# A Mamba, attention and experts kernel: four samples in the loop's body instead of two

## What was changed

`SAMPLES` goes from 2 to 4, so that `plan` orders four samples at once: the first two-sample body and 15 turns of the loop become a first four-sample body and 7 turns. In `plan`, the exponential of an attention pass now also follows the exponential of the pass before it, and a mask follows the mask before it.

```diff
-    SAMPLES = 2
+    SAMPLES = 4
...
-                    add(("aexp", p), "act", 0.115 + 0.00098 * (e - a), d + 0.6, ("score", 4 * p + 3), k and ("sum", k - 1) or None)
+                    add(("aexp", p), "act", 0.115 + 0.00098 * (e - a), d + 0.6, ("score", 4 * p + 3), k and ("sum", k - 1) or None, p and ("aexp", p - 1) or None)
                     if diags[p]:
-                        add(("mask", p), "pool", 0.46, d + 0.7, ("aexp", p))
+                        earlier_ = [o for o in range(p) if diags[o]]
+                        add(("mask", p), "pool", 0.46, d + 0.7, ("aexp", p), earlier_ and ("mask", earlier_[-1]) or None)
```

## The program it belongs to

```python
# layer 0: for each direction, over the 22 tokens of a sequence
def step(h, inp):
    dt_l, B_l, C_l, u_l = inp
    dA = jnp.exp(dt_l[:, :, None] * A)                    # 256 channels x 16 states
    h = dA * h + (dt_l * u_l)[:, :, None] * B_l[:, None, :]
    y = jnp.einsum('bds,bs->bd', h, C_l)
    return (h, y)
...
x = x + _L0_conv_ref(_gn(x), ...)                         # both directions, fused, layer norm
# layer 1
t = _to_tokens(x)
t = t + _L1_attn_ref(_ln_t(t), ...)                       # e = exp(w2 . tanh(f_i + g_j + b1) + b2), below the diagonal
t = t + _L1_ffn_ref(_ln_t(t), ...)                        # 8 experts, top 2
```

## Where the time went without the edit

| | |
|---|---|
| time, median of 3 runs | 13813.96 us (13797.54 to 13827.68) |
| the profiled execution, its own time | 13783.84 us |
| its span in the profile | 13782.1 us |
| VectorE (DVE) busy | 11830.1 us, 86% of the span |
| ScalarE (ACT) busy | 11440.1 us, 83% |
| TensorE (PE) busy | 10755.5 us, 78% |
| GpSimd (POOL) busy | 9726.7 us, 71% |
| mean granted clock of TensorE | 0.842 |

### One profiled run, no edit

One profiled execution on the slowest core, in us unless ns is written; L12 is line 12 of the kernel. 1 busy time (PEld: TensorE's weight loads), 2 busy tenths in 40 slices (PEclk: granted clock), 3 DMA queues, 4 the chain that ended last, 5 costly groups with the idle time before them and its releaser, 6 DMA issues. The chain is left out here.

```text
span 13782.1 us, 195826 instructions
## 1 busy us (share of the span) xinstructions
PE 10755.5 (78%) x60204; PEld 4764.8 (35%) x60204; DVE 11830.1 (86%) x15542; ACT 11440.1 (83%) x21393; POOL 9726.7 (71%) x6199
## 2 busy tenths in 40 slices
PE   4778877777877777877777787877777887777786
PEld 1333333333333333333333333333333333333333
DVE  7888888888888989888898888888888888888983
ACT  4888888888888888888888888888888888888886
POOL 5777777777777777777777777776777777777773
PEclk7888888888888888888888888888888888888887
DMA  4555555555555555555555555555555555555552
GB/s 139 155 156 156 155 157 160 156 157 156 158 155 157 156 157 158 159 159 156 156 163 157 156 160 152 161 157 154 160 158 157 158 155 158 159 155 159 159 158 76
DMA packets 1470477, 2133.85 MB, mean 155 GB/s; under 512 B 85556, under 2 KB 1447917, under 8 KB 1469295
## 3 DMA queue, kind: packets, MB, share of 16 engines
q1 hardware_dynamic: 1469294, 2120.00, 51.3%
HBM read 1898.05 MB, written 221.65 MB: 154 GB/s over the span
## 5 line engine op out<-in xcount | busy, mean ns | idle before, releaser
L835 POOL TENSOR_TENSOR DBU<-RR,BR 128x924 f32<-128x924 f32 (+1 forms) x3072 | 6699.8, 2186 | 3099.8 <-DVE ps L1221 2309.6
L1221 DVE TENSOR_TENSOR_SCAN ps<-ps,DBU 128x484 f32<-128x484 f32 (+1 forms) x6144 | 6717.9, 1128 | 917.5 <-ACT ps L892 519.4
L950 ACT ACTIVATE THS<-GR,FC 128x512 f32<-128x512 f32 (+6 forms) x10752 | 5758.9, 598 | 237.3 <-PE ps L1084 220.0
L892 ACT ACTIVATE ps<-RR,aneg 128x484 f32<-128x484 f32 (+1 forms) x6144 | 3803.7, 642 | 956.9 <-DVE HC L1231 747.7
L1084 PE MATMUL ps<-THS,w2b 128*32 128x512 f32 (+8 forms) x21504 | 2655.5, 568 | 1201.0 <-ACT THS L950 1019.1
L1231 DVE TENSOR_TENSOR HC<-ps,CR 128x924 f32<-128x924 f32 (+1 forms) x3072 | 3478.2, 1133 | 112.0 <-PE ps L1036 27.7
L1036 PE MATMUL ps<-HC,sel 128*32 128x484 f32 (+1 forms) x12288 | 1700.9, 676 | 424.7 <-DVE HC L1231 424.2
L1048 PE MATMUL ps<-XP,w_conv 128*128 128x462 f32 (+1 forms) x3088 | 1416.1, 602 | 60.9 <-PEq L1376 30.6
L1084 PEld LDWEIGHTS ps<-THS,w2b 128*32 128x32 f32 x21504 | 569.3, 117 | 2535.8 <-ACT THS L950 1588.0
L843 POOL TENSOR_TENSOR PR<-PR,X3T 128x1024 f32<-128x1024 f32 x352 | 831.8, 2363 | 211.5 <-DMA PR<-hand_g 209.9
L1036 PEld LDWEIGHTS ps<-HC,sel 128*32 128x32 f32 x12288 | 423.7, 125 | 1590.2 <-issue 935.4
(11 more groups left out here) (130 smaller groups left out, 10390.6 us busy)
## 6 DMA issues: line engine op xcount, KB each, us to landing
RR<-hand SPq DMA_DIRECT2D x4096, 231.0 KB
RR<-hand SPq DMA_DIRECT2D x2056, 242.0 KB
PR<-hand_g SPq DMA_DIRECT2D x352, 512.0 KB, 6.7
BR<-hand_bc SPq DMA_DIRECT2D x256, 231.0 KB
CR<-hand_bc SPq DMA_DIRECT2D x256, 231.0 KB
hand<-DT SPq DMA_DIRECT2D x128, 462.0 KB, 5.3
hand<-SP SPq DMA_DIRECT2D x128, 462.0 KB, 5.9
BR<-hand_bc SPq DMA_DIRECT2D x130, 242.0 KB
```

Of the source, the lines that this page charges most:

```text
L835: pool.tensor_tensor(DBU[:, K % 2, :, 0:w], RR[:, K // 2 % 2, 1, g % 2, 0:w].unsqueeze(1).broadcast_to([P, NSH, w]), BR[:, u % 2, :, 0:w], ...
L892: act.activation(ps[:, DA_BANK + K % 2 * NSH + j, 0:w], RR[:, K // 2 % 2, 0, g % 2, 0:w], ACT.Exp, scale=aneg[:, d, HALF * hb + 2 * t + pa ...
L950: act.activation(THS[:, t % RING, 0:width(p, q)], GR[:, start_of(p, q):edges(p)[1]], ACT.Tanh, bias=FC[:, 16 * kt + 4 * q + r:16 * kt + 4 ...
L1221: dve.tensor_tensor_scan(a, a, DBU[:, K % 2, j, 0:w], 0.0, ALU.mult, ALU.add).then_inc(scan_done, 1)
```

## Measured

Faster: a run takes 0.55% less time than it did.

The kernel with four samples in a body takes 13726.69 us (median of 4 runs, 13708.80 to 13734.97) against 13816.68 us before in the same comparison (13797.54 to 13827.68): a ratio of 0.9945, 95% interval 0.993 to 0.996. It is 90 us faster.

The account below looks back on a forecast made before the run. The prediction took VectorE's recurrence to bound the kernel, with ScalarE nearly as full. Eight boundaries fewer at 13.0 to 14.3 us each give 104 to 114 us; 13814 less 109 is 13705 us, range 13625 to 13775 us.

Parts of the forecast that it names:

- VectorE's recurrence bounds the steady part: Inside bodies, two scans and one product a step keep VectorE busy 50.05 of 55 us, 91%.
- ScalarE is nearly as full: In the 55 us ahead of a boundary ScalarE is busy 53.20 us, so it has little to give.
- a boundary costs VectorE 13.0 to 14.3 us: Between bodies: 14.28 us of VectorE work in 30 us, where 91% would be 27.3; by the timeline some 14 us lost.
- everything drains there: At a boundary between bodies all work runs out; last product starts at 6810.00 us, next scan at 6827.43 us.
- the barrier and the restart: At a boundary, the next scan comes after these, 17.43 us from the last product's start; GpSimd's restart put down to issue.
- eight boundaries go, and the work stays: Between bodies, 15 boundaries become 7, saving 104 to 114 us; work, bytes moved and 96 steps a sample unchanged.
- a third and a fourth sample keep the pace: Inside a body, added samples take near 414 us without gaps, as the queue behind the recurrence looks the same.
- The way to the other side that it named: Four-sample plan's order costs 16 samples 10 us each, 160 us in all, ending at 13865 us; chance of slower 0.06.
- The sum of 109 us: Whole kernel: total saving from eight removed boundaries, taking 13814 us to 13705 us.

## Afterwards

### Why the prediction was right, and where one step missed

The main cause of the measured 90 us is that 8 of 15 boundaries between bodies are gone, and with each of them both of its parts. From the last product of a sample to the first of the next, a boundary took 20.84 us in the mean; where it stood, the changed kernel takes 6.15 us. With the old order kept and only the stop taken out, it was 12.57 us and the kernel took 13759 us, against 13813 before and 13728 changed on the same chip. So the stop (barrier, clearing, jump back, restart) is 8.3 us of a boundary. The left-over sums, attention and expert work that the two-sample plan puts at its end, for which VectorE and GpSimd wait in their order, is 6.4 us.

Point by point:

- That VectorE's recurrence bounds the steady part, and that ScalarE is nearly as full: borne out in so far as the busy time hardly changed (11830 and 11840 us of VectorE) and the kernel got shorter by its gaps.
- That a boundary costs VectorE 13.0 to 14.3 us: nearly right. From product to product it is 20.84 less 6.15, thus 14.7 us, just above. The prediction said that everything drains there, but told the gap as "the barrier and the restart", one thing; 6.4 us of it are the drain of the plan's own end, which goes only because four samples are planned at once. Eight such gaps are 118 us.
- That eight boundaries go, and the work stays: right (15 and 7; 2120.00 MB of data by DMA both times).
- That a third and a fourth sample keep the pace: this step missed. The 118 us of the gaps came out as 85 to 90 us, so about 30 us, 1 us a sample, were given back inside the samples. The time of a sample from first to last product was 406.3 and 409.6 us before, as the old plan has two kinds of sample; with four they were 410.1, 415.5, 402.6 and 413.2 us. With the old order and only the stops between pairs of bodies taken out they were 409.7, 407.6, 406.2 and 409.0 us. So the second was slower by about 8 us, the fourth by 4, and the third faster by 4. In the second, the plan of four does the statistics for the fourth sample early, in steps 64 to 80, which took 76.0 us in the mean against 71.2 us in the old order; what is done early there is missing later, and the third sample is lighter for it. Such a shift alone would cancel; that it leaves a net loss is measured, but which instruction of the order loses it was not isolated, and the slow fourth sample has no cause shown. TensorE's granted clock was also lower in those steps of the second sample, 0.79 against 0.87 in the mean, and no run separates the two. How much of it is order is also less sharp than the sum looks, as single executions of one kernel differ by 20 to 50 us.
- The way to the other side that it named, that the orders of third and fourth samples cost 10 us each: the order did change and did cost, but the second and fourth samples lost and the third gained. With eight samples in a body the mean step inside a sample stayed (4.3026 against 4.3041 us) and the kernel took 13660 us.
- The sum of 109 us was then some 20 us too high, by two misses that go against each other: gaps worth 118 instead of 109 us, and a loss inside the samples of some 30 us that was taken as zero. The gaps taken 9 us too small made up for about a third of the loss taken as nothing, which is luck.

### What to carry to other kernels

When a loop's body is planned as a whole, its boundary costs more than its barrier: look at the last 10 us ahead of it, and ask whether engines still wait for each other over left-over work. An unrolling that only puts two bodies in succession gets the barrier's part (53 us here), one that plans across the seam gets the drain too (85 us). A planner's new order shifts work between samples, so sum over all the samples of a body before calling one of them faster.

### What the runs showed of the hardware

A stop of all engines in mid-flow, with nothing cleared and no jump back, cost 3.4 us by the times (27 us for eight, with intervals that overlap) and 1.2 us by the trace, in the mean of the eight seams. At the stop whose timeline is shown, GpSimd had the product for the next scan done ahead, which it has not at a boundary.

The jump back seems to have a price of its own. The first boundary of the kernel before enters the loop without a jump back and took 18.3 us from product to product; the 14 that jump back took 19.7 to 21.9 us, 21.0 in the mean, thus about 2.7 us more. In the changed kernel it is 17.0 against 20.1 to 22.6 us. The difference lies behind the left-over work: from its end to the first scan the first boundary of the kernel before took 6.3 us, the others 8.8 us in the mean. No run takes out the jump alone.

The Trainium skill puts a compare-and-branch at about 108 ns (Advanced Engine Details and Errata, Control Flow Timing). The 2.7 us measured here are far more than that. In the section ISA Cache of the same page, the Trainium skill says that an engine's instruction cache is 32 KB (128 KB on TensorE), in lines of 256 instructions, and that there are only two lines. A body of four holds some 2900 instructions on VectorE in the trace, those that only wait or count included, so that a fetch after the jump would fit; no run here measured a fetch by itself.
